# Linear map of each pair started half a body ahead, both sign parts added by the VectorE, a ring of eight mask pieces

**Trace summary.** The page is one execution under the profiler, slowest core; times in us unless marked ns, Lnnn a source line. Parts: engine busy times, 40 slices in busy tenths (PEclk is TensorE's granted clock), DMA queues, the critical chain, the costliest instruction groups (busy, mean ns, idle before and its releaser), DMA issues.

```text
span 460.0 us, 5946 instructions
## 1 busy us (share of the span) xinstructions
PE 444.9 (97%) x2080; PEld 317.9 (69%) x2080; DVE 314.0 (68%) x491; ACT 311.2 (68%) x387; POOL 4.1 (1%) x13
## 2 busy tenths in 40 slices
PE   7988899999999999999999999899999999999996
PEld 2465677777777777777777777678787887644443
DVE  1565875757575757575757685677665575789986
ACT  2788758586858585768576766677677667556652
POOL 0100000000000000000000000000000000000000
PEclk9899999999999999999999999999999999999999
DMA  7999999999999999999999999999999997923334
GB/s 286 416 416 418 414 419 379 414 371 417 371 426 396 421 368 421 369 420 375 426 407 420 401 421 372 419 378 410 390 422 380 337 388 299 360 94 143 160 155 184
DMA packets 30110, 166.54 MB, mean 362 GB/s; under 512 B 5619, under 2 KB 6003, under 8 KB 13684
## 3 DMA queue, kind: packets, MB, share of 16 engines
q1 hardware_dynamic: 26242, 153.09, 83.1%
q10 hardware_dynamic: 3826, 12.97, 7.4%
HBM read 153.46 MB, written 12.58 MB: 361 GB/s over the span
## 4 chain that ended last, share of the span: by engine, by line
PE 86%; DMA 7%; DVE 3%; issue 2%; ACT 1%; ACTq 1%; DVEq 0%
PE dif L450 24%; PE lin L474 11%; PE lin L475 11%; PE lin L476 11%; DMA ring_i<-in_mask 6%; PE ab L385 5%; PE dif L602 5%; PE ab L430 3%; PE lin L602 3%; PE ab L423 3%; PE ab L602 2%; PE dif L376 2%; PE ab L399 1%; PE ab L406 1%; PE dif L586 1%
## 5 line engine op out<-in xcount | busy, mean ns | idle before, releaser
L649 ACT ACTIVATE ring<-ring_i 128x1024 fp32r<-128x1024 int32 x161 | 162.9, 1051 | 42.5 <-DMA ring_i<-in_mask 41.9
L450 PE MATMUL dif<-ring,xs 128*128 128x512 f32 x504 | 170.7, 420 | 7.6 <-ACT ring L649 4.3
L450 PEld LDWEIGHTS dif<-ring,xs 128*128 128x128 f32 x504 | 87.6, 189 | 34.0 <-ACT ring L649 9.1
L475 PE MATMUL lin<-w_lo,xw 128*128 128x512 f32 x240 | 94.2, 393 | 0.0
L474 PE MATMUL lin<-w_hi,xw 128*128 128x512 f32 x240 | 94.2, 392 | 0.0
L476 PE MATMUL lin<-w_hi,xs 128*128 128x512 f32 x240 | 94.0, 392 | 0.0
L933 DVE TENSOR_SCALAR ring<-ring_i 128x1024 fp32r<-128x1024 int32 x95 | 63.9, 685 | 2.1 <-DMA ring_i<-in_mask 1.4
L476 PEld LDWEIGHTS lin<-w_hi,xs 128*128 128x128 f32 x240 | 45.1, 188 | 10.3
L475 PEld LDWEIGHTS lin<-w_lo,xw 128*128 128x128 f32 x240 | 45.0, 188 | 10.3
L474 PEld LDWEIGHTS lin<-w_hi,xw 128*128 128x128 f32 x240 | 45.1, 188 | 10.2
L940 DVE SCALAR_TENSOR_TENSOR h2t<-dif,const,h2t 64x1024 f32<-64x1024 f32 x31 | 39.7, 1280 | 6.2 <-ACT h2t L663 5.7
(11 more groups left out here) (154 smaller groups left out, 482.3 us busy)
## 6 DMA issues: line engine op xcount, KB each, us to landing
ring_i<-in_mask SPq DMA_DIRECT2D x128, 1024.0 KB, 8.8
w_raw<-in_w2t SPq DMA_DIRECT2D x8, 512.0 KB, 11.2
back<-x_scratch SPq DMA_DIRECT2D x8, 512.0 KB, 7.2
out<-back SPq DMA_DIRECT2D x8, 512.0 KB, 2.6
x_keep<-in_x ACTq DMA_DIRECT2D x7, 512.0 KB, 8.4
x_odd<-in_x ACTq DMA_DIRECT2D x7, 512.0 KB, 8.0
out<-x_keep SPq DMA_DIRECT2D x7, 512.0 KB, 2.6
x_scratch<-x_odd ACTq DMA_DIRECT2D x6, 512.0 KB, 7.7
```

The lines of the kernel that those rows point to most:

```text
L450: mm = pe.matmul(dif[par][:, i, :], lhs, ring[:, t % R, i * HALF:(i + 1) * HALF], start=(c == 0), stop=(c == KC - 1))
L475: pe.matmul(lin[:, i, :], xw[:, k, :], w_lo[:, k, cols], start=False, stop=False)
L649: nc.scalar.activation(ring[:, t % R, :], ring_i[:, t % R, :], ACT.Copy, scale=2.0, bias=-1.0)\
```

**Old kernel.**

| what | value |
|---|---|
| TensorE busy | 444.9 us, 97% of the span |
| VectorE busy / ScalarE busy | 314.0 / 311.2 us, 68% each |
| DMA | 166.54 MB, 361 GB/s read and written over the span |
| ScalarE conversions of mask pieces (L649) | 161, mean 1051 ns; 41.9 us idle before them on the mask's DMA |
| difference matmuls (L450) | 504, mean 420 ns |
| TensorE busy in 20 to 45 and 45 to 70 us | 21.25 and 22.55 of 25 us |
| eight transposes of x1 in one body (L423) | 1.11 us |

**Reference program.**

```
y    = x . cond_weights[itok]                      # 64 x 64 map of the rows
x1   = x + softmax-weighted shifts of y            # by autocorrelation; one shift for these inputs
h2   = x1 @ W.T + b + coeff * (x1 @ (2*mask - 1))  # mask: 1024 x 1024 int32 per item
out  = x1 + int8_linear(quantize(h2))              # one scale: max |h2| over all items
```

**Change tried.** The ring has eight pieces. The linear map of a pair starts at step 13 of the body before (four halves) and ends at step 8 of its own (twelve halves); the first body does its own sixteen and four of the next pair. ScalarE copies the finished linear sum into h2, and VectorE adds both sign parts onto it in two operations per item. High part and side-by-side copy of the next x1 are made together at step 12. x1 of pairs 11 and 13 stays on chip, so six pairs go to DRAM and back. The last pair's differences are no longer split off to the end; its h2 is transposed at step 12 for the first item. Weights load earlier, and the second half of the int8 weights is loaded and converted later.

```diff
-R = 10
+R = 8
...
-ODD_STORED = tuple(range(3, LAST, 2))
+ODD_STORED = (3, 5, 7, 9)
 LATE_STORED = (0, 1)
 LATE_TOP = LAST - 3
 LATE_AT = {(9, 0): 1, (11, 0): 0}
-ON_CHIP = (2, 4, 6, 8, 10, 12, 14)
+ON_CHIP = (2, 4, 6, 8, 10, 11, 12, 13, 14)
...
-HALVES = ((0, 0), (1, 0), (0, 1), (1, 1), (2, 0), (2, 1), (3, 0), (3, 1),
-          (4, 0), (4, 1), (5, 0), (6, 0), (7, 0), (5, 1), (6, 1), (7, 1))
-LOW_DONE = HALVES.index((7, 0))
-
-
-
-DVE_STEPS = (1, 3, 4, 12, 13, 15)
-DVE_FIRST = (1, 3, 5, 13, 15)
+HALVES = tuple((k, i) for k in range(KC) for i in range(2))
+FIRST_LINEAR = (0, 1, 1, 1, 2, 1, 2, 2, 1, 2, 2, 1, 0, 0, 0, 0)
+OWN_LINEAR = (1, 2, 1, 2, 1, 2, 1, 1, 1, 0, 0, 0, 0, 0, 0, 0)
+AHEAD_LINEAR = (0, 0, 0, 0, 0, 0, 0, 0, 0, 0, 0, 0, 0, 1, 1, 2)
+
+
+
+DVE_STEPS = (1, 3, 4, 6, 12, 13)
+DVE_FIRST = (1, 3, 5, 8, 12, 13)
...
+    if t >= CHUNKS - 2:
+        return t == CHUNKS - 1
+    if t == 1:
+        return True
     return (t - LEAD) % STEPS in (DVE_STEPS if t >= STEPS + LEAD else DVE_FIRST)
...
 def linear_halves(p, s):
 
-    if p == LAST - 1 and s >= 5:
-        return [(p, h) for h in ((0, 1), (2,), (3, 4), (5,), (6, 7), (8,), (9, 10), (11,), (12, 13), (14,), (15,))[s - 5]]
-    if s >= 5:
-        return [(p, s - 5)]
-    if s < 4 and p > 0:
-        return [(p - 1, h) for h in ((11,), (12,), (13,), (14, 15))[s]]
-    return []
-
-
-
-LAST_HALVES = {1: (0,), 2: (1,), 3: (2, 3), 4: (4,), 5: (5, 6), 6: (7,), 7: (8, 9), 8: (10,), 9: (11, 12), 10: (13,),
-               11: (14, 15)}
+    own = FIRST_LINEAR if p == 0 else OWN_LINEAR
+    first = sum(own[:s]) + (sum(AHEAD_LINEAR) if p > 0 else 0)
+    halves = [(p, first + j) for j in range(own[s])]
+    if p < LAST:
+        halves += [(p + 1, sum(AHEAD_LINEAR[:s]) + j) for j in range(AHEAD_LINEAR[s])]
+    return halves
...
             load_w(0)
             load_w(1)
             load_mask(1)
+            load_w(2)
             load_mask(2)
-            load_w(2)
+            load_w(3)
             load_mask(3)
-            load_w(3)
-            load_mask(4)
+            load_w(4)
+            load_w(5)
+            load_w(6)
 
             for p in range(PAIRS):
...
+            sp.wait_ge(lin_mm, PAIRS)
+            sp.dma_start(w_words[1][:], wqt[:, KC // 2:KC, :]).then_inc(wq_in[1], 16)
+            sp.dma_start(bias_late[:], consts[:, 0:L].broadcast_to([P, L])).then_inc(bias_late_in, 16)
...
+            def transpose_last_h2():
+
+                pe.wait_ge(s_sb, B - 1)
+                pe.wait_ge(ht_sb, 2 * LAST)
+                for half in range(2):
+                    for c in range(4):
+                        mm = pe.transpose(quarters(half)[:, c, :], h2t[:, LAST, 4 * half + c, :], eye[:])
+                    mm.then_inc(ht_mm, 1)
...
-                for i in range(1 if t >= CHUNKS - KC else 2):
+                for i in range(2):
                     mm = pe.matmul(dif[par][:, i, :], lhs, ring[:, t % R, i * HALF:(i + 1) * HALF],
                                    start=(c == 0), stop=(c == KC - 1))
                 mm.then_inc(sign_used, 1)
-            def last_difference():
-
-                for c in range(KC):
-                    lhs = xs[LAST % 2][:, c, 2:4, :].rearrange("p a r -> p (a r)")
-                    mm = pe.matmul(dif[1][:, 1, :], lhs, ring[:, (CHUNKS - KC + c) % R, HALF:L],
-                                   start=(c == 0), stop=(c == KC - 1))
-                mm.then_inc(last_sum, 1)
...
             def linear(p, h):
                 k, i = HALVES[h]
-                if k == 0:
-                    wait(pe, h2_sb, 2 * p - 1 + i)
+                if h == 0:
+                    wait(pe, lin_sb, p)
                 if h % 8 == 0:
                     pe.wait_ge(xw_sb, 2 * p + h // 8 + 1)
+                    pe.wait_ge(xt_lo_sb, 2 * p + h // 8 + 1)
...
+                    for pair, h in linear_halves(p, s):
+                        linear(pair, h)
...
-            def xt_high(n):
-                wait(act, lin_mm, n - 1)
-                for half in range(2):
-                    act.wait_ge(xt_mm, 2 * n + half + 1)
-                    nc.scalar.activation(xs[n % 2][:, 4 * half:4 * half + 4, 0:4:3, :],
-                                         quarters(half).rearrange("p k (a r) -> p k a r", a=2), ACT.Copy)\
-                        .then_inc(xt_hi_sb, 1)
-
-            def side_by_side(p, half):
-                if half == 0:
-                    wait(act, lin_first, p)
-                else:
-                    wait(act, lin_mm, p)
+            def xt_high(n, half):
+                act.wait_ge(xt_mm, 2 * n + half + 1)
+                nc.scalar.activation(xs[n % 2][:, 4 * half:4 * half + 4, 0:4:3, :],
+                                     quarters(half).rearrange("p k (a r) -> p k a r", a=2), ACT.Copy).then_inc(xt_hi_sb, 1)
+
+            def side_by_side(n, half):
+                wait(act, lin_mm, n)
                 ks = slice(4 * half, 4 * half + 4)
-                act.wait_ge(xt_hi_sb, 2 * p + half + 1)
-                nc.scalar.activation(xw[:, ks, :].rearrange("p k (a r) -> p k a r", a=2), xs[p % 2][:, ks, 0:4:3, :],
+                act.wait_ge(xt_hi_sb, 2 * n + half + 1)
+                nc.scalar.activation(xw[:, ks, :].rearrange("p k (a r) -> p k a r", a=2), xs[n % 2][:, ks, 0:4:3, :],
                                      ACT.Copy).then_inc(xw_sb, 1)
...
-            def scaled_other_part(b):
-                act.wait_ge(sign_used, KC * b + KC)
-                r, other_rows = rows_of(b % 2), rows_of(1 - b % 2)
-                if 0 <= LATE_TOP - b // 2 < len(LATE_STORED):
-                    act.wait_ge(late_stored[LATE_TOP - b // 2], 16)
-                if b == 2 * (LAST - 2):
+            def evac_linear(p):
+                act.wait_ge(lin_mm, p + 1)
+                if 0 <= LATE_TOP - p < len(LATE_STORED):
+                    act.wait_ge(late_stored[LATE_TOP - p], 16)
+                if p == LAST - 2:
                     act.wait_ge(xb_sb, LAST - 1)
-                if b == 2 * LAST - 2:
+                if p == LAST - 1:
                     act.wait_ge(x1_sb, PAIRS)
-                if b == 2 * LAST:
+                if p == LAST:
                     act.wait_ge(wq_dve, KC // 2)
-                nc.scalar.activation(h2_of(b // 2)[r, :].rearrange("p (n c) -> p n c", n=2), dif[b % 2][other_rows],
-                                     ACT.Copy, scale=const[other_rows, b:b + 1]).then_inc(dif_sb, 1)
+                nc.scalar.activation(h2_of(p).rearrange("p (n c) -> p n c", n=2), lin[:], ACT.Copy).then_inc(lin_sb, 1)
...
-                    if s == 0 and 0 <= o < LAST - 1:
-                        scaled_other_part(2 * p - 1)
-                    if s == 1 and p < LAST:
-                        side_by_side(p, 0)
                     if s == 3 and n < PAIRS:
                         evac_folded(n)
-                    if s == 4 and p < LAST:
-                        side_by_side(p, 1)
                     if s == 5 and n < PAIRS:
                         squares(n)
                     if s == 10 and n < PAIRS:
                         exponentials(n)
+                    if s == (12 if p == 0 else 9):
+                        evac_linear(p)
                     if s == 12 and n < PAIRS:
-                        xt_high(n)
+                        for half in range(2):
+                            xt_high(n, half)
+                            side_by_side(n, half)
                     if s == 6 and p > 0 and m < PAIRS:
                         load_x(m)
                     if s == 15 and m < PAIRS:
@@ -736,26 +700,15 @@
                         store_odd(n)
                     if (p, s) in LATE_AT:
                         store_late(LATE_AT[p, s])
-                    if p == 0 and s in (15,):
-                        weights_high(7)
                     if p > 0 or s + LEAD >= SIGNS_AHEAD:
                         convert(STEPS * p + s + LEAD)
-                    if p == 0 and s in (2, 5, 8, 11, 13):
-                        weights_high({2: 2, 5: 3, 8: 4, 11: 5, 13: 6}[s])
-                    if s == 0 and p == LAST:
-                        side_by_side(p, 0)
-                        scaled_other_part(2 * p - 1)
-                    if s == 2 and p == LAST:
-                        side_by_side(p, 1)
-                    if s == 9:
-                        scaled_other_part(2 * p)
-                    if p == LAST and s in (12, 13, 14):
-                        act.wait_ge(last_lin, 2)
-                        integer_weights(s - 8)
+                    if p == 0 and s in (2, 4, 5, 7, 8, 9):
+                        weights_high({2: 2, 4: 3, 5: 4, 7: 5, 8: 6, 9: 7}[s])
 
             act.wait_ge(sign_used, CHUNKS)
             nc.scalar.activation(last_dif[:, 0:HALF], dif[1][:, 0, :], ACT.Copy).then_inc(last_dif_act, 1)
-            integer_weights(7)
+            for k in range(KC // 2, KC):
+                integer_weights(k)
...
-            def both_parts(b):
```

(139 more changed lines are left out.)

**Estimate beforehand.** The prediction took TensorE to bound the middle, so that only waits count: 461.5 + 14 x 2.8 (waits in the bodies) - 6.2 (gain in the first body) is 494 us, range 472 to 508.

**Outcome.** The edit cost 11.8% of the run time.

The change made the kernel slower: 515.52 us against 461.45, a ratio of 1.1182 with a 95% interval of 1.1114 to 1.125. The profiled execution took 520.32 us, 4.8 above the median; its span is 518.5 us. A run over 1.5% above the fastest of the same kernel counts as slow and stays out of a comparison.

What follows compares the result with a forecast made beforehand.

Steps and rivals of the forecast that it cites:

- TensorE bounds the middle: Middle: TensorE is busy 25.00 of 25 us, its matmuls stay, so a middle body cannot become shorter.
- The size of the hole: Middle bodies, after step 8's linear halves: TensorE waits 2.5 to 3.5 us in each of 14, 35 to 49 us.
- The smaller squeeze that it named on ScalarE: Middle bodies: evacuating the linear sum, some 1.05 us, stands ahead of converting piece 11, with only pieces 9 and 10 ready.
- The gain of 6.2 us at the start: First body: nine more linear halves, 9 x 0.69 = 6.2 us, run in time in which TensorE stood idle.
- The ring of eight "still covers the transfers": Mask transfers: eight ring pieces still cover them; no cost was counted.
- The two pairs of x1 kept on chip: Body's traffic: two pairs fewer to store take off about 1 MB, not the limit once TensorE waits.
- The end: End of the kernel: changes by a microsecond or two, no direction given in the sum.

Runs made afterwards that it cites:

- the filler: Changed kernel with 16 unused dummy bf16 matmuls before the linear half of step 8 and 10 before that of step 9, first body only: 515.29 us.

**Why the direction was forecast and the size was not.**

**Main cause: a hole in every middle body.** The change ends a pair's linear halves at step 8, so that steps 9 to 12 hold two difference matmuls each, about 0.46 us. The next linear half needs the low part of the new x1, and VectorE has that ready only after x1 itself, an evacuation of h2, two additions of 1.28 us and a conversion. A middle body went from 23.05 to 26.45 us, 3.4 us. In the profiles the 13 bodies after the first make up 43.0 us of the 58.5 us between the two executions (54 us between the medians). With the halves spread over steps 0 to 11, and the evacuation and the additions that belong to them moved behind, the kernel took 497.85 instead of 515.52 us, and with ten ring pieces besides 488.88; the ten pieces alone gave 517.26. So 26.6 us came back by closing part of this hole, with the ring that this then asks for; in the profiles the same 13 bodies became 25.6 us shorter with both. The bodies then still take 24.6 us; that the remaining 1.5 us are the rest of the same hand-over is read from the waits and was not tried.

**That TensorE bounds the middle: right.** It was busy for 25 of 25 us there before, and for 22.17 after; its waits, 2.84 us as counted in one body of the profile, are what made the bodies longer.

**The size of the hole: the mechanism right, the term mis-sized.** The prediction counted the links one by one: 7.3 us of VectorE from the end of step 8's linear halves, against 3.85 us of TensorE's own work. That difference is 3.45 us, and it gave a range of 2.5 to 3.5 us of waiting. The chain of one body shows 7.3 us (259.4 to 266.7 us in the profile after), and a body became 3.4 us longer. But the sum took 2.8 a body: 14 x 0.6 is 8 us too few. The smaller squeeze that it named on ScalarE, a conversion behind the copy of the linear sum, is there too, with 0.45 us of waiting in that body. The Trainium skill, "PSUM — Partial Sum Buffer", section "Engine vs sequencer instructions", says that the queues of ScalarE and VectorE are strictly first in, first out, and that matmuls start in program order. The trace agrees: the low part, whose first high part was there at 264.24 us, started at 265.88, behind the additions and one conversion.

**The gain of 6.2 us at the start: wrong, the step that put the time outside the range.** With 3.4 us a body and this gain the same sum gives 461.5 + 14 x 3.4 - 6.2 = 503 us, inside the range of 472 to 508. The prediction let the first body do nine more linear halves in TensorE's idle time. The first body became 13.6 us longer in the profile instead. The idle time could not take work whose weights had not come: at step 8 TensorE waited 4.0 us for a low weight, itself behind the conversion of a mask piece whose transfer landed 13.46 us after its issue. While it waited it released no mask pieces, and the DMA, at 407 GB/s in 32 to 36 us, fell to 96 in 44 to 48, where it moved 420 GB/s in the kernel before. Of the 13.6 us, 9 x 0.69 = 6.2 are linear work moved forward. It leaves the last two bodies, but the time from the last body's mark to the end did not fall, it rose by 2.9 us. Two parts of the rest were tried. Dummy matmuls kept the clock up and shortened the first body to 37.49 us in the profile, while the total, 515.29 us, stayed. The ring has a share: from the start of the span to the first body's end, eight pieces alone took 52.19 us instead of 49.69 in the kernel before, and ten pieces took 60.06 instead of 62.35 in the changed kernel, also without a gain in the total (517.26). Late weights as what is left are read from the chain; the order of the loads was not tried.

**The ring of eight "still covers the transfers": wrong where TensorE does not wait.** In the kernel before, eight pieces alone cost 10.4 and 17.0 us (472.52 and 479.12 against 462.1). In the changed kernel ten pieces gave nothing (517.26). The two costs do not add: in a body of 26.45 us the hole gives the masks time to land, and with the halves spread ten pieces are worth 9.0 us (488.88 against 497.85). The same probably holds back the run in which only the additions of the first item came later: with 511.62 us it gave 3.9 us where 15 to 23 were expected, and VectorE's wait for masks rose from 8.7 to 29.8 us in 120 to 340 us. That is read from the waits; these later additions were not tried alone with ten pieces. The two pairs of x1 kept on chip took 2.1 MB of traffic away by the pages, writes and reads together, not about 1 MB, but the run with ten pieces sends them to DRAM again and is no slower beyond its interval; a gain of the ring and a cost of this traffic could cancel in it.

**The end: a microsecond or two expected, 2.9 us lost in the profile.** Here the prediction gave no direction, and 6.2 us of linear work had left this stretch, so some 9 us (2.9 and 6.2) were lost in it. TensorE's waits behind the last mark rose from 0.7 to 6.4 us; the rest stays open. The longest of them is plain in the timeline of the kernel after: the copy of the linear sum of the last pair but one waits until the last pair's x1 is made, as the tables for that lie in the memory that the copy writes, and TensorE then waits for the conversion behind that copy.

```profile
419.53 1.02 ACT L628 ACTIVATE h2t<-lin 128x1024 f32<-128x1024 f32 x1 [5.08 <-DVEq L867]
...
421.55 1.08 PE L460 MATMUL dif<-ring,xs 128*128 128x512 f32 x2 [2.74 <-ACT ring L615]
```

**What to carry to other kernels.**

Where one engine is busy all the time, a reordering of its work can only lose in the steady state, unless it takes work away: look for the stretch that the new order leaves thin, sum the other engines' programs across it, link by link, and put that sum into the forecast as it comes out. Work moved into idle time needs its operands there; if that idle time is a wait for transfers, an engine that runs its program in order can block on the moved work and stop releasing buffers, as in the first body here. Buffer depth that seems free in a slower schedule is tested in the faster one.

**What was not expected of the hardware.**

One cost hid the other: two ring pieces fewer cost 10.4 and 17.0 us (two runs) in a kernel with bodies of 23.05 us, and two more gained nothing in one with bodies of 26.45.

The stall in the first body shows in the clock. After TensorE had been busy for 0.83 us of 32 to 36 us, its granted clock was 0.50, the 1.2 GHz level, from 36 us on, and linear matmuls started 0.43 us apart instead of 0.23 from 38 to 49 us. The Trainium skill, "TensorE: Matmul & The Clock Gate", section "Wait — 56ns, not 53.3ns?", gives 426.7 ns for 512 columns at the low level and 215.7 at the high one. The trace agrees for the low level; at the high one 0.23 us was measured here. In the profiled execution the second body had a mean clock of 0.83 in 75 to 85 us and took 28.81 us; with the filler, in its profile, it took 26.43. The median time did not move with the filler, so these marks are no part of the verdict.
